# A windowed attention kernel: projections leave PSUM on 128 partitions and are placed by transfers, with 32 by 32 position tables

### Which function is being tuned?

```python
win = windows(pad(layer_norm(x)))                 # (Bn, 196, 384); windows at the edge are padded
qkv = win @ qkv_w + qkv_b                         # split into q, k, v of 12 heads of 32
attn = einsum('bqc,bkc->bqk', q * HD ** -0.5, k)
Rh, Rw = rel_pos_h[coords], rel_pos_w[coords]     # (14, 14, 32) each: own position, key's position
rel_h = einsum('bhwc,hkc->bhwk', r_q, Rh)         # 14 numbers per query: one per key row
rel_w = einsum('bhwc,wkc->bhwk', r_q, Rw)         # 14 numbers per query: one per key column
attn = softmax(attn + rel_h[..., :, None] + rel_w[..., None, :])
out = (attn @ v) @ proj_w + proj_b
x = shortcut + out
x = x + gelu(layer_norm(x) @ fc1_w + fc1_b) @ fc2_w + fc2_b
# then two Hartley transforms with an 8-block two-layer product between them
```

### Which lines change?

Queries and keys leave PSUM in whole instructions on 128 partitions, into `qst` and `kst`, and 4 transfers (queries) or 12 (keys) of each group copy the heads to their places in `qaug` and `kaug`. The position tables become 32 by 32 per head, so that each multiplication of 128 by 128 becomes four on the diagonal. The row part is evacuated by ScalarE to `hrow` as float32, VectorE adds it to the column part as that leaves PSUM, into `wst`, and 4 transfers place the sums. The multiplications by the unit matrix, `hrow_lo` and `unit` are gone. `qaug` holds two groups in turn instead of three. The loads of the next image's input are issued tile by tile, and the steps of the side work are moved.

```diff
-def columns_in_set(queries, kept, h):
+def columns_in_set(queries, kept, rows, h):
 
     first, places, _ = SETS[h]
     grid = kept.rearrange("p (c r) -> p c r", r=W)
     main = grid[:, 0:FULL * places, :].rearrange("p (x c) r -> p x r c", x=FULL)
+    image = rows.rearrange("p (r c) -> p r c", c=W)
+    across = image[:, :, 0:FULL * WS].rearrange("p r (x c) -> p x r c", x=FULL)[:, :, :, first:first + places]
     right, bottom, corner = blocks_of(queries)
     full = queries[:, 0:NF].rearrange("p (x r c) -> p x r c", x=FULL, c=WS)
-    pairs = [(full[:, :, :, first:first + places], main[:, :, 0:FULL * WS, :]),
-             (bottom[:, :, :, first:first + places], main[:, :, FULL * WS:W, :])]
+    triples = [(full[:, :, :, first:first + places], main[:, :, 0:FULL * WS, :], across[:, :, 0:FULL * WS, :]),
+               (bottom[:, :, :, first:first + places], main[:, :, FULL * WS:W, :], across[:, :, FULL * WS:W, :])]
     if h == 0:
         rest = grid[:, FULL * places:FULL * places + EDGE, :].rearrange("p c r -> p r c")
-        pairs += [(right, rest[:, 0:FULL * WS, :]), (corner, rest[:, FULL * WS:W, :])]
-    return pairs
+        triples += [(right, rest[:, 0:FULL * WS, :], image[:, 0:FULL * WS, FULL * WS:W]),
+                    (corner, rest[:, FULL * WS:W, :], image[:, FULL * WS:W, FULL * WS:W])]
+    return triples
...
-place("aggregate", 1, 0, [6])
-place("transpose", 1, 0, [9, 9, 11, 11, 14, 16, 18, 19, 22, 23])
-place("project", 0, 1, [0, 0, 1, 2, 3, 3, 4, 5, 5, 6, 6, 7, 7])
-place("project", 0, 2, [7, 8, 10, 12, 13, 13, 14, 15, 15, 16, 17, 20, 22])
-place("project", 1, 0, [24, 25, 26, 26, 26, 27, 28, 28, 29, 29, 31, 32, 32])
-place("out", -1, 0, [10, 18, 19, 21, 23, 25, 27, 30])
-place("spread", 1, 0, [1, 1, 2, 2, 2, 2, 2, 2, 4, 5])
-place("normalise", 1, 0, [8, 8, 8, 9, 9, 9, 11, 11, 11, 13])
-INVERSE_AT = 7
-RESIDUAL = {25: (0, 0), 26: (0, 1), 27: (0, 2), 28: (0, 3), 1: (-1, 4), 2: (-1, 5), 3: (-1, 6), 4: (-1, 7)}
+place("aggregate", 1, 0, [4])
+place("transpose", 1, 0, [7, 11, 12, 12, 15, 15, 17, 18, 22, 23])
+place("project", 0, 1, [0, 1, 2, 2, 3, 3, 4, 5, 6, 7, 8, 9, 10])
+place("project", 0, 2, [10, 10, 10, 11, 13, 14, 17, 17, 17, 18, 19, 20, 21])
+place("project", 1, 0, [25, 25, 26, 26, 27, 27, 27, 28, 28, 29, 30, 31, 32])
+place("out", -1, 0, [8, 16, 21, 22, 23, 24, 27, 29])
+place("spread", 1, 0, [1, 2, 2, 2, 2, 3, 3, 3, 3, 3])
+place("normalise", 1, 0, [6, 8, 8, 8, 9, 9, 10, 11, 11, 12])
+INVERSE_AT = 5
+RESIDUAL = {26: (0, 0), 27: (0, 1), 28: (0, 2), 29: (0, 3), 0: (-1, 4), 1: (-1, 5), 2: (-1, 6), 3: (-1, 7)}
...
-        relw = sb("relw", [P, 2, WS, GH, HD])
+        relw = sb("relw", [P, 2, WS, HD])
...
-        qaug = sb("qaug", [P, NG, 2, TOK])
+        qaug = sb("qaug", [P, 2, 2, TOK])
...
-        hrow, hrow_lo = (ctx.enter_context(nc.sbuf_tensor(n, [P, TOK], F32R)) for n in ("hrow", "hrow_lo"))
-        unit = ctx.enter_context(nc.sbuf_tensor("unit", [P, P], F32R))
+        hrow = sb("hrow", [P, TOK])
+        qst, kst, wst = sb("qst", [P, TOK]), sb("kst", [P, TOK]), sb("wst", [P, TOK])
...
+            def distribute(i, g, n):
+
+                group = i * NG + g
+                if TASKS[n] == "q2":
+                    sp.wait_ge(q_ready, (group + 1) * 3)
+                    for head in range(GH):
+                        rows, at = slice(head * HD, (head + 1) * HD), 64 * (head % 2)
+                        sp.dma_start(qaug[at:at + HD, group % 2, head // 2, :], qst[rows, :]).then_inc(q_placed, 16)
+                elif TASKS[n] == "k1":
+                    sp.wait_ge(k0_ready, group + 1)
+                    sp.wait_ge(k1_ready, group + 1)
+                    for head in range(GH):
+                        rows, at = slice(head * HD, (head + 1) * HD), 64 * (head % 2)
+                        to = kaug[at:at + HD, g, head // 2, :, :]
+                        sp.dma_start(to[:, 0:FULL * FULL, :], kst[rows, 0:NF].rearrange("p (x k) -> p x k", k=KEYS))\
+                            .then_inc(k_placed, 16)
+                        edge = NF + 4 * SMALL
+                        sp.dma_start(to[:, FULL * FULL:NWIN - 1, 0:SMALL],
+                                     kst[rows, NF:edge].rearrange("p (x k) -> p x k", k=SMALL)).then_inc(k_placed, 16)
+                        sp.dma_start(to[:, NWIN - 1, 0:EDGE * EDGE], kst[rows, edge:TOK]).then_inc(k_placed, 16)
+                elif TASKS[n] == "w1":
+                    sp.wait_ge(columns_ready, (group + 1) * 2)
+                    for head in range(GH):
+                        rows, at = slice(head * HD, (head + 1) * HD), 64 * (head % 2) + HD
+                        sp.dma_start(qaug[at:at + HD, group % 2, head // 2, :], wst[rows, :]).then_inc(w_placed, 16)
...
+                for n, kind, image, parity, g, k in beside(j, q):
+                    if kind == "project":
+                        distribute(image, g, k)
+                    elif kind == "transpose" and image + 1 < B:
+                        sp.wait_ge(xhT_done, image * NTL + k + 1)
+                        load_tile(image + 1, k)
+                    elif kind == "out" and k % 4 == 3:
+                        store(image, k // 4)
...
             def evacuate(i, g, n, bank):
                 kind, h = TASKS[n][0], int(TASKS[n][1])
-                if kind == "v" or (kind == "k" and h == 1):
+                if kind in "vw" or (kind == "k" and h == 1):
                     return
                 act.wait_ge(proj_done, (i * NG + g) * NTASK + n + 1)
+                group = i * NG + g
                 if kind == "h":
 
-                    for dst, src in places_in_set(hrow.rearrange("p (c r) -> p r c", r=W),
+                    if group:
+                        act.wait_ge(columns_ready, group * 2)
+                    for dst, src in places_in_set(hrow.rearrange("p (r c) -> p r c", c=W),
                                                   ps[:, bank, 0:SET_ROWS[h] * W].rearrange("p (s c) -> p s c", c=W), h):
                         last = nc.scalar.activation(dst, src, ACT.Identity)
                     last.then_inc(rows_ready, 1)
                     return
-                if kind == "w":
-                    for head in range(GH // 2):
-                        rows = slice(head * HD, (head + 1) * HD)
-                        at = 64 * (head % 2) + HD
-                        for dst, src in columns_in_set(qaug[at:at + HD, g, head // 2, :],
-                                                       ps[rows, bank, 0:SET_ROWS[h] * W], h):
-                            last = nc.scalar.activation(dst, src, ACT.Identity)
-                    last.then_inc(columns_act, 1)
-                    return
                 if kind == "k":
-                    for head in range(GH):
-                        rows = slice(head * HD, (head + 1) * HD)
-                        at = 64 * (head % 2)
-                        flat = kaug[at:at + HD, g, head // 2, :, :].rearrange("p x k -> p (x k)")
-                        last = nc.scalar.activation(flat[:, 0:HALF], ps[rows, bank, :], ACT.Identity,
-                                                    bias=kb[rows, g:g + 1], scale=SCALE)
-                    last.then_inc(k0_ready, 1)
+                    if group:
+                        act.wait_ge(k_placed, group * N_KEYS_PLACED)
+                    nc.scalar.activation(kst[:, 0:HALF], ps[:, bank, :], ACT.Identity, bias=kb[:, g:g + 1],
+                                         scale=SCALE).then_inc(k0_ready, 1)
                     return
                 first, size = PIECES[h]
                 src = ps[:, bank, 0:size]
@@ -461,17 +493,13 @@
                 for dst, part in piece_in_image(src, qstd, h):
                     last = nc.scalar.activation(dst, part, ACT.Identity, bias=qkb[:, g:g + 1])
                 last.then_inc(q_plain, 1)
-                for head in range(GH):
-                    rows = slice(head * HD, (head + 1) * HD)
-                    at = 64 * (head % 2)
-                    last = nc.scalar.activation(qaug[at:at + HD, g, head // 2, first:first + size], src[rows, :],
-                                                ACT.Identity, bias=qkb[rows, g:g + 1])
-                last.then_inc(q_ready, 1)
+                if group and h == 0:
+                    act.wait_ge(q_placed, group * N_PLACED)
+                nc.scalar.activation(qst[:, first:first + size], src, ACT.Identity, bias=qkb[:, g:g + 1]).then_inc(q_ready, 1)
...
             def out_of_projection(i, g, n, bank):
                 kind, h = TASKS[n][0], int(TASKS[n][1])
-                if kind == "q" or (kind == "k" and h == 0):
+                if kind in "qh" or (kind == "k" and h == 0):
                     return
-                if kind == "h":
-                    dve.wait_ge(rows_ready, (i * NG + g) * 2 + h + 1)
-                    low, high = (t.rearrange("p (c r) -> p r c", r=W) for t in (hrow_lo, hrow))
```

(115 more changed lines are left out.)

### What does the profiler show before the change?

How to read it: one execution, slowest core, us unless ns; L and a number is a source line. 1 busy time by engine, 2 the same in 40 slices (tenths; PEclk the granted TensorE clock), 3 DMA queues, 4 the chain that set the end, 5 groups by cost and what they waited for, 6 DMA issues and landing times. The chain is left out here.

```text
span 2917.2 us, 54356 instructions
## 1 busy us (share of the span) xinstructions
PE 2734.5 (94%) x20252; PEld 2115.7 (73%) x20252; DVE 1443.8 (49%) x3231; ACT 1453.5 (50%) x4267; POOL 693.6 (24%) x668
## 2 busy tenths in 40 slices
PE   4999999999999999999959999999999979999996
PEld 3667676676777777776638888888888866766663
DVE  3667656676676666665743333333333333333335
ACT  3675666656666666656434344343343323444440
POOL 1233333333323333333421111111211210111110
PEclk8999999999999999999979999999999989999998
DMA  5000010100101010010031111111111124563337
GB/s 141 1 23 1 2 66 1 45 23 16 52 1 45 23 45 23 2 45 1 24 134 36 46 49 35 46 49 35 49 46 35 52 73 142 142 157 89 90 91 283
DMA packets 100410, 164.71 MB, mean 56 GB/s; under 512 B 16084, under 2 KB 93780, under 8 KB 98884
## 3 DMA queue, kind: packets, MB, share of 16 engines
q1 hardware_dynamic: 78760, 132.62, 15.5%
q10 hardware_dynamic: 21472, 29.67, 2.9%
HBM read 98.55 MB, written 63.70 MB: 56 GB/s over the span
## 5 line engine op out<-in xcount | busy, mean ns | idle before, releaser
L413 ACT ACTIVATE prob<-ps,nmax 98x196 f32<-98x196 f32 (+2 forms) x1056 | 433.7, 424 | 446.4 <-DVE nmax L503 445.0
L384 POOL TENSOR_TENSOR prob<-prob,rinv 98x784 f32<-98x784 f32 (+2 forms) x264 | 394.3, 1494 | 953.8 <-DVE rinv L509 953.5
L702 PE MATMUL ps<-xT,wqkv 128*128 128x392 f32 (+2 forms) x720 | 290.3, 547 | 12.8 <-ACT xT L424 10.1
L1063 ACT ACTIVATE p_hid<-psp,p_fc1b 128x512 f32<-128x512 f32 x192 | 132.6, 690 | 337.4 <-PE psp L1158 218.1
L503 DVE TENSOR_REDUCE nmax<-ps 98x4 f32<-98x784 f32 (+2 forms) x264 | 254.9, 966 | 87.3 <-PE ps L769 75.9
L1156 PE MATMUL psp<-p_w_hi,p_hid_hi 128*128 128x384 f32 x768 | 266.5, 347 | 0.0
L1157 PE MATMUL psp<-p_w_lo,p_hid_hi 128*128 128x384 f32 x768 | 258.9, 337 | 0.0
L1158 PE MATMUL psp<-p_w_hi,p_hid_lo 128*128 128x384 f32 x768 | 258.8, 337 | 0.0
L769 PE MATMUL ps<-kaug,qaug 64*98 64x196 f32 (+2 forms) x2496 | 237.7, 342 | 19.0 <-DVE attnT L540 12.2
L1131 DVE TENSOR_TENSOR p_hid_lo<-p_hid,p_hid_hi 128x512 fp32r<-128x512 f32 x192 | 132.8, 692 | 237.9 <-ACT p_hid_hi L1067 237.9
L1156 PE MATMUL psp<-p_xn_hi,p_w_hi 128*128 128x512 f32 x576 | 231.3, 401 | 5.9 <-DVE p_xn_lo L1096 5.9
(11 more groups left out here) (150 smaller groups left out, 4869.6 us busy)
## 6 DMA issues: line engine op xcount, KB each, us to landing
ztm<-z SPq DMA_DIRECT2D x68, 192.0 KB, 3.6
y<-yo ACTq DMA_DIRECT2D x17, 768.0 KB, 3.4
xr<-in_x SPq DMA_DIRECT2D x16, 768.0 KB, 4.6
x<-xr SPq DMA_DIRECT2D x16, 768.0 KB, 3.6
p_xt<-x SPq DMA_DIRECT2D x64, 192.0 KB, 3.0
x<-p_xt SPq DMA_DIRECT2D x64, 192.0 KB, 2.3
z<-p_zt SPq DMA_DIRECT2D x64, 192.0 KB, 1.9
xres<-x SPq DMA_DIRECT2D x8, 1536.0 KB, 13.5
```

Of the source, the lines that this page charges most:

```text
L384: nc.gpsimd.tensor_tensor(pr, pr, rinv[0:nq, q % 3, :].unsqueeze(2).to_broadcast([nq, GH, KEYS]), ALU.mult).then_inc(prob_ready, 1)
L413: last = nc.scalar.activation(prob[0:nq, q % 3, head, :], ps[0:nq, 2 * (q % 2) + head % 2, (head // 2) * KEYS:(head // 2 + 1) * KEYS], ACT ...
L702: last = nc.tensor.matmul(ps[:, bank, 0:size], wqkv[:, c, base:base + P], xT[:, parity, c, first:first + size], start=(c == 0), stop=(c == ...
```

### How fast was the old version?

| | |
|---|---|
| median of 3 runs | 2918.73 us |
| the profiled execution's own time, beside its span | 2918.96 us, span 2917.2 us |
| mean granted TensorE clock | 0.972 of full speed |
| TensorE matmuls busy | 2734.5 us (94%), 20252 instructions |
| TensorE weight loads busy | 2115.7 us (73%) |
| VectorE busy | 1443.8 us (49%), 3231 instructions |
| ScalarE busy | 1453.5 us (50%), 4267 instructions |
| GpSimd busy | 693.6 us (24%) |
| transfers | 164.71 MB, mean 56 GB/s |

### What was predicted before the run?

The prediction took TensorE to bound the attention stage. Its terms, -36 us of TensorE work, -10 of idle time and +9 of transfer waits and start, summed to -37 us: 2,881 us, range 2,845 to 2,920.

### Did it help?

New time over old: 0.9731, so faster.

The changed kernel takes 2836.65 us (median of 4 runs, 2835.55 to 2843.08) against 2915.95 us before (4 runs, 2913.16 to 2920.82): a ratio of 0.9731, interval 0.9709 to 0.9752, or 79 us less. The forecast was 2,881 us with a range of 2,845 to 2,920. The profiled execution took 2843.08 us, the longest of the four, at a mean granted clock of 0.975 where the other three had 0.977 to 0.980; its span is 2841.3 us.

What follows compares the result with a forecast made beforehand.

Steps and rivals of the forecast that it cites:

- TensorE bounds the attention stage: Attention stage: TensorE is busy for 490.19 of 500 us, VectorE and ScalarE near 65%, so TensorE's own pieces decide.
- TensorE's term: Position matmuls: unit-matrix multiplications deleted, 32 by 32 tiles take 6.7 us per group; 1.5 us less in 24 groups, 36 us.
- the products with v: Nearest rows for narrow tiles on four column groups: 26 ns at 56 columns, 36 ns at 98, used to cost the tiles.
- Return from the shorter evacuations on ScalarE and VectorE: Attention: both engines lose some two thirds of operations on 32 partitions, returning about 10 us of TensorE's idle time.
- The 2% of idle time: TensorE's idle share in the attention stage, taken as the most that shorter evacuations by themselves could return.
- Waits for transfers: Score matmuls wait for queries and columns to land: 0.3 us on each group, 7 us in all.
- 2 us at the start: Added time at the kernel's start, put at 2 us, counted with the transfers against the gain.
- The way to the other side: Position matmuls: 32 by 32 tiles don't overlap, a group costs 13 us instead of 8.2; kernel about 3,030 us.

### Why the prediction had the side right and the size wrong

The kernel became faster by 79 us (2915.95 to 2836.65), where 37 were forecast. Two causes of like size carry the gain. The cheaper position work on TensorE, with the columns' new way, brings about 42 us: with queries and keys evacuated straight into place and the side work in its old order, so that the 32 by 32 tables, the addition on VectorE, the placing of the columns, the two-group `qaug` and the loads tile by tile were left of the change, the kernel took 2876.38 us against 2917.95. Evacuating queries and keys on 128 partitions and placing them by transfers brings another 36: with it the same kernel took 2840.66 us. The new order of side work adds no more than the remaining 4 us, which is within the intervals. The shares depend on that order: under the new one, evacuating queries and keys straight into place cost the whole 79 us (2915.84 us), with 126 us of TensorE's idle time ahead of the MLP instead of 63.5.

- **TensorE bounds the attention stage: right.** It was busy for 490 of 500 us in a stretch before and for 489 after, and the MLP started 77 us earlier with 67 us less of TensorE's busy time.
- **TensorE's term, forecast at 36 us (8.2 us per group to 6.7): right in kind, too small, and wrong in its parts.** Its position matmuls, timed row by row, went from 8.2 to 5.8 us per group, 2.4 us less where 1.5 had been forecast. The row part took 17 to 22 ns per instruction on small tiles, where 28 to 35 had been read from the products with v; it fell from 3.34 to 2.17 us. The column part gained nothing from the small tiles (3.96 to 3.90 us). The forecast put both parts at about 120 ns per instruction before the change, though the same 28 instructions took 3.34 us in the row part and 3.96 in the column part. The column part reads the queries at a stride of 128 bytes: made to read neighbouring words, and so the numbers of other queries, it took 2.2 us. By themselves the small tables are worth 23 us (the changed kernel with the large ones took 2859.77 us) and the unit matrix 16 (the kernel before without it took 2902.73 us). The Trainium skill, SBUF — State Buffer, section "Door 1: The DMA port swizzle", names such a mechanism: full bandwidth needs at least two accesses to the same 16-byte line, and 4 float32 is as far as one can stride for free. By that rule the column part should be the slower one, and the trace agrees (31 ns against 17 for 64 columns).
- **Return from the shorter evacuations on ScalarE and VectorE, forecast at 10 us: this is the step that failed.** It was capped by TensorE's idle time. Under the old order of side work idle time did move by about that much (12 us, 74.8 against 63.2, with evacuation straight into place against transfers), but the same waits also cost clock: 1.3 us of waiting for ScalarE, and two shorter waits, stood in seven of the eight images ahead of a stretch at the lower clock, 3.4 or 6.8 us long before the change and 6.8 us in the kernel that evacuated straight into place under the old order. In it work of 1.48 us took 2.77. In the kernel with transfers that stretch stays at full clock, and about 15 us of busy time come back so. The term measured 36 us instead of 10, and under the new order 79. The 2% of idle time was no bound on what ending it is worth.
- **Waits for transfers, 7 us, and 2 us at the start: the first too small, the second of the wrong sign.** TensorE's waits ahead of scores for none of the engines, where the landings are the last thing to come, rose from 2.1 to 20.0 us between 100 and 1,350 us (11 times, at most 3.1 us), 18 us where 7 had been forecast. The first scores started 8 us earlier (78.6 to 70.3 us). In the main that isn't due to the evacuations of queries and keys, since with these straight into place the first scores still started at 71.0 us, nor to the unit matrix alone, as leaving it out of the kernel before gave 76.4 us. The rest of the change brings it, and no run says which part.
- **The way to the other side, tiles that don't overlap: it did not occur.** 64 instructions of 64 columns took 1.09 us, or 17 ns each, where the forecast had put one that doesn't overlap at about 60; on the full array the row part's instructions took 119 ns each (28 in 3.34 us), and the four small ones in the place of each took 78 (112 in 2.17 us). The Trainium skill, TensorEngine Tiling (Array Packing), section "Key Properties", states that different tiles can load weights and multiply in parallel; the trace agrees.
- **The range ended at 2,845, 8 us above the time.** Set against the runs, the forecast had 36 - 9 = 27 us for the cheaper position work with its waits and start, where 42 were measured (43 us less of TensorE's busy time and a start 8 us earlier, against 9 us more of idle time), and 10 us for the shorter evacuations, where 36 were measured. Both misses point to the same side. The position matmuls by themselves fell by some 58 us (2.4 us in each of 24 groups). TensorE's busy time fell by only 43 with queries and keys still evacuated straight into place, and that kernel spent about 72 us at the lower clock against 51 before, which takes back 10 us or so.

What stays open: why the kernels with less work on TensorE (the kernel before without the unit matrix, and the changed one with neighbouring reads) spent some 17 and 20 us more at the lower clock than those they are compared with. Each has short waits ahead of the drops, but no run held the waits fixed while the work changed. Nor did a run take apart what makes up the 42 us: the placing of the columns by transfers, the addition on VectorE, the two-group `qaug` and the loads tile by tile always changed together.

### What carries over to other kernels?

Short evacuations can be worth more than the bottleneck engine's idle time shows, since a wait ahead of it can be followed by a stretch at half clock: look at the granted clock behind each wait and charge it to the wait. Where matmuls of one shape stream with different strides, cost each by a row with its own stride, and don't expect smaller tiles to help the one that is held by its reading. An order of side work that is set for short evacuations needs them: undoing the short evacuations alone cost 79 us here, undoing both cost 40, and undoing the order alone cost 4, within the intervals.

### What did the runs show of the hardware?

- Four 32 by 32 float32 tiles on the diagonal overlap although they write to one PSUM bank: 17.0 ns per instruction at 64 columns (1.09 us for 64) and 22.5 ns in the set that mixes 96 and 64 (1.08 us for 48).
- The same instructions, with the moving operand at a stride of 128 bytes, took 31 and 40 ns. With 128 by 128 tables and the same stride a column part took the same 3.9 us.
- Behind 3 us with 2.12 us of matmuls in them TensorE ran at 0.53 of full speed for 6.4 us and at 1.00 after that. Over the seven images with such a wait the lower level lasted 3.4 us four times and 6.8 us three times. A saving of 27 us of TensorE's work in the kernel before shortened it by 16 us, with 9 of the other 11 in the granted clock; a saving of 40 us in the changed kernel shortened it by 15 in the medians, with 12 us in new idle time and about 10 in the clock of the profiled executions.
- A transfer of 128 KB from SBUF to SBUF on 32 partitions landed after 2.4 us (median of 96), four of them issued together after 2.8 to 3.0 us.
